# One summed bias row instead of eight, a two-slot input ring and wider broadcast tiles in a fused layernorm, attention and expert-FFN kernel

## The chip, the cores and the metric

The kernel runs on one Trainium2 chip, as one program on all eight of its cores. Each core takes two of the sixteen sequences (a sequence has 2048 tokens of 1024 numbers) and computes them with no exchange between cores. The time of a run is the device time of the slowest core, in microseconds (us). The profile shows one execution, on the slowest of its cores.

## The reference, cut to what matters

```python
xn = _layernorm(x)
s  = attention(xn)              # 16 heads; keys and values from a strided 3-tap convolution of xn
# expert FFN, every expert for every token:
h = gelu(einsum('nd,edh->neh', xf, w1) + b1)          # 8 experts, 1024 -> 2048
y = einsum('neh,ehd->ned', h, w2) + b2                # 2048 -> 1024, one bias row b2[e] per expert
out = (y * norm_g[:, None, None]).sum(axis=1)         # sum over the experts, one factor per token
g = silu(out)
return x + s * g
```

Because the factor norm_g belongs to the token and not to the expert, the eight bias rows b2[e] enter the result only as their sum.

## The kernel before, in words

All instructions are recorded by `emit` (line 147), in program order, with the tiles (`Buf` objects) that each reads and writes; `body` (line 711) then hands each engine its own instructions in that order, with a wait where a tile was last written or read by another engine. Each engine works strictly through its list. DMAs are issued from two lists, that of SyncE (SP) and that of GpSimd (POOL). In each list the DMAs take two semaphores in turn, and a DMA is issued only after the one before it on its semaphore, two places back in the list, has landed.

**Prepass.** The weights come in f32. GpSimd loads them in pieces of 1 MB (bf16) into `attn_o` and `qt_sb` in turn, converting them on the way, and writes each piece back to DRAM as bf16: 8 pieces for the four attention matrices (`awb`), then for each of the 8 experts 4 pieces of w1 (`w1b`) and 4 of w2 (`w2b`). Lines 253 and 255 are these loads and stores. Ahead of them, lines 259 and 261 load the b2 table, 8 rows, into `qt_sb` and write it to DRAM as bf16 (`b2b`).

**For each sequence b** (two per core):

1. Layernorm, 16 tiles of 128 tokens. L343 loads a tile into one of three slots `xt` (SP's list); L346 (VectorE) sums it; L349 (ScalarE) squares it and sums the squares, and its elementwise result, which nobody reads, goes into `xntm`; some 128x1 operations follow; L370 (VectorE) writes the normalised tile into `xntm`; L378 (TensorE) transposes it in 8 pieces, L382 (ScalarE) evicts them to `xn`, and the gate (L298 to L331) computes norm_g. For b = 0, L390 then copies all of x to the output in DRAM, 16 MB.
2. Convolution on VectorE (L396 to L409), then keys (L426) and values (L441), with the weights from L413 and L416 in `W1H` and `W2H`.
3. For each half Hh of the sequence (1024 tokens): the expert FFN, called a pass here, so that there are four passes in all; then attention for that half (L564 to L657), and the product with the gate, added into the output by DMA (L670).

**A pass** goes over 8 experts e, over two halves uh of the hidden dimension, and over two blocks tsub of 512 tokens. For each (e, uh), SP loads 2 MB into `W1H` (L460), once the last matmul that reads the old content is done, and 2 MB into `W2H` (L465). Both are single buffers. For each tsub there are 64 matmuls of L480 (8 groups of 8, each of 512 columns), each group evicted with Gelu by ScalarE (L487) into `regA`; then 64 matmuls of L509: 4 token tiles by 2 output halves, in `pC` and `pD` in turn, 8 matmuls in each, and each group is added to the accumulator `yb` by VectorE (L530, or copied there first by L525). Where uh is 1, each group gets a ninth matmul, L516: a weight of one row (`onesB`, 1x128 ones) times the expert's bias row `rowA` (1x512), which adds the bias to all 128 tokens. `rowA` is loaded anew for each expert (L471). In the last (e, uh), L540 (ScalarE) applies Silu with the factor norm_g.

```python
stop=(uc == 7 and uh == 0))
if uh == 1:
    last = e.matmul(py[:, :], onesB[0:1, :],
                    rowA[0:1, ocn * 512:(ocn + 1) * 512],
                    start=False, stop=True)
```

**In attention**, for each of 8 pairs of heads, ScalarE computes reciprocals of the softmax sums (L619, L623), TensorE broadcasts them over 128 partitions (L628, L630), ScalarE evicts the broadcast into a tile `RB` (L635), and VectorE multiplies the two heads' outputs by it (L639, L643).

Of the kernel before, what the change touches and what calls it, by code (L numbers as in the profile page):

```python
# [8 lines left out]
F32 = mybir.dt.float32  # L9
BF16 = mybir.dt.bfloat16  # L10
AF = mybir.ActivationFunctionType
ALU = mybir.AluOpType
# [20 lines left out]
def build_program(seq=2048, bpc=2, debug=False):  # L33
# [42 lines left out]
    with ExitStack() as es:  # L76
# [10 lines left out]
        xt_sl = [sb(f"xt{i}", [128, D], F32) for i in range(3)]  # L87
# [4 lines left out]
        RB = [sb(f"RB{i}", [128, 512], BF16) for i in range(2)]  # L92
        sg_sl = [sb(f"sg{i}", [128, 512], F32) for i in range(2)]
        recips = sb("recips", [1, 2 * 512], BF16)
        rtmp = sb("rtmp", [1, 512], F32)
        onesF = sb("onesF", [1, 128], F32)
        onesB = sb("onesB", [1, 128], BF16)
        selA = sb("selA", [1, 128], BF16)
# [16 lines left out]
        lnst = sb("lnst", [128, 3, 8], F32)  # L115
# [61 lines left out]
        bXT = [Buf(f"xt{i}") for i in range(3)]  # L177
        bTM = [Buf("tm0"), Buf("tm1")]
# [4 lines left out]
        bJ8 = Buf("junk8"); bRT = Buf("rtmp")  # L183
        bONE = Buf("onesF"); bONEB = Buf("onesB"); bSelA = Buf("selA"); bSelB = Buf("selB"); bID = Buf("ident")
# [28 lines left out]
        emit('vector', lambda e: e.memset(onesB[:, :], 1.0), writes=[bONEB])  # L213
        emit('vector', lambda e: e.memset(epsc[:, 0:1], EPS_LN), writes=[bEPS])
# [33 lines left out]
        def prepass(src_ap, dst_ap, wide=False):  # L248
# [39 lines left out]
        for b in range(bpc):  # L288
# [47 lines left out]
            def sl(i, j):  # L336
                return lnst[:, i % 3, j:j + 1]
            for i in range(NT):
                s = i % 3
                sm = i % 2  # L340
# [8 lines left out]
                emit('scalar', (lambda s, sm, i: lambda e: e.activation(  # L349
                        out=xn_tm[sm][:, :], in_=xt_sl[s][:, :], func=AF.Square,  # L350
                        accum_out=sl(i, 1)))(s, sm, i),
                     reads=[bXT[s]], writes=[bTM[sm], bLN])
# [17 lines left out]
                emit('vector', (lambda s, sm, i: lambda e: e.tensor_scalar(  # L370
                        out=xn_tm[sm][:, :], in0=xt_sl[s][:, :], scalar1=sl(i, 2),
                        scalar2=sl(i, 6), op0=ALU.subtract, op1=ALU.mult))(s, sm, i),
                     reads=[bXT[s], bLN], writes=[bTM[sm]])
                for cc in range(8):
                    p = cc % 2
                    pslot = trslot[p]
                    pbuf = [bS1a, bS1b][p]
                    emit('tensor', (lambda sm, cc, pslot: lambda e: e.transpose(  # L378
                            pslot, xn_tm[sm][:, cc * 128:(cc + 1) * 128], identS[:, :]))(
                                sm, cc, pslot),  # L380
                         reads=[bTM[sm], bID], writes=[pbuf])
# [73 lines left out]
            for Hh in range(NHALF):  # L455
                ht0 = Hh * HALF

                for e_i in range(NE):
                    for uh in range(2):
# [10 lines left out]
                        if uh == 1:  # L470
                            emit('sync', (lambda e_i: lambda e: e.dma_start(  # L471
                                    out=rowA[:, :], in_=d_b2b[e_i:e_i + 1, :]))(e_i),
                                 writes=[bRowA], extra=[ev_b2p])
                        for tsub in range(NCH):
# [25 lines left out]
                            for tl in range(4):  # L500
                                tg = tsub * 4 + tl
                                for ocn in range(2):
                                    py, pyb = [(pC, bpC), (pD, bpD)][ocn]
                                    def ymm(e, tl=tl, ocn=ocn, py=py, e_i=e_i,
                                            uh=uh, tsub=tsub):
# [14 lines left out]
                                        return last  # L520
                                    rd = [bA, bW2] + ([bONEB, bRowA] if uh == 1 else [])
# [253 lines left out]
```

How the kernel before makes its waits and increments, by code:

```python
        def body(eng, name):  # L711
            for (e, ws, fn, sem, evv) in items:
                if e != name:
                    continue
                for (s, v) in ws:
                    nv = rank[id(s)][v] * unit[id(s)]
                    key = (name, id(s))
                    if hw.get(key, -1) >= nv:
                        continue
                    hw[key] = nv
                    eng.wait_ge(s, nv)
                ins = fn(eng)
                if ins is not None and sem is not None \
                        and evv in waited.get(id(sem), ()):
                    ins.then_inc(sem, unit[id(sem)])
```

## Time and profile before

| | us |
|---|---|
| median of the two runs | 6428.39 |
| the two runs | 6230.22 and 6626.56 |
| the profiled execution | 6232.87 |
| its span on the slowest core (core 1) | 6231.2 |
| TensorE busy, of that span | 5037.3 (81%) |
| ScalarE busy | 1701.2 (27%) |
| VectorE busy | 1020.5 (16%) |

The profiled execution stands within 3 us of the lower of the two runs; the median is the mean of one run at that level and one far above it. Times in the trace are counted from the start of the span. A duration such as "379 ns" of one matmul contains its way through the array; matmuls follow each other faster than that, so how long a group takes is read from the starts in the timeline. PEld are TensorE's weight loads, SPq and POOLq the DMAs that SP and POOL issue.

### The profile page before, as it was taken

To read this page: it belongs to the slowest core of one execution; us is meant where nothing else is said; L and a number is where in the kernel's file an instruction comes from. 1 tells how busy PE (TensorE), PEld (TensorE's weight loads), DVE (VectorE), ACT (ScalarE), POOL (GpSimd) and SP (SyncE) were. 2 spreads that over 40 slices of the span, in tenths; PEclk is the share of its full clock that TensorE was granted. 3 is DMA by queue.
4 is the path that set the end of the run, shared out by engine and by line. 5 is a ranking of instruction groups with operands and counts; after the bars stand their busy time and mean duration, and the time that the engine had idled before them with its cause. 6 is when DMAs were issued, how large, how long until landed. Compare 5 with 4: busy or idle time off the path is not lost.

```text
span 6231.2 us, 62563 instructions; the slowest of 8 cores (6201.1 to 6231.2 us)
## 1 busy us (share of the span) xinstructions
PE 5037.3 (81%) x21220; PEld 1926.7 (31%) x21220; DVE 1020.5 (16%) x1618; ACT 1701.2 (27%) x2645; POOL 177.4 (3%) x218
## 2 busy tenths in 40 slices
PE   1189999995689999986633999999866999999766
PEld 0033344431134444431111344444211344444211
DVE  2211111110011111110023211111100111111100
ACT  4111111135421111134533111111444111111444
POOL 1010110100000000000000000000000000000000
PEclk9999999995689999995655999999865999999765
DMA  8988889830122221220021112121110222222011
GB/s 158 174 184 191 206 196 209 200 104 0 27 54 68 68 75 61 79 67 6 9 44 50 62 65 82 55 81 57 52 27 3 79 68 68 68 68 76 33 14 14
DMA packets 240175, 499.19 MB, mean 80 GB/s; under 512 B 8020, under 2 KB 49108, under 8 KB 239620
## 3 DMA queue, kind: packets, MB, share of 16 engines
q1 hardware_dynamic: 151268, 327.32, 16.8%
q0 software_dynamic: 88608, 167.87, 14.8%
q8 instruction: 189, 3.10, 0.2%
q14 instruction: 110, 0.90, 0.1%
HBM read 478.45 MB, written 109.07 MB: 94 GB/s over the span
## 4 chain that ended last, share of the span: by engine, by line
PE 71%; DMA 10%; ACT 9%; issue 4%; DVE 3%; another core or an unknown queue 2%; POOL 0%; ACTq 0%; DVEq 0%; POOLq 0%; SPq 0%
PE pSC L480 25%; PE pC L509 14%; PE pD L509 14%; PE pSC L583 3%; ACT Xt L595 3%; DMA attn_o<-w 3%; DMA qt<-w 2%; PE pC L607 2%; PE pC L611 2%; PE pD L607 1%; DMA W2H<-w2b 1%; ACT regA L487 1%; DMA out<-sg 1%; ACT recips L623 1%
## 5 line engine op out<-in xcount | busy, mean ns | idle before, releaser
L480 PE MATMUL pSC<-xn,W1H 128*128 128x512 bf16 x8192 | 1790.9, 379 | 9.7 <-DMA W1H<-w1b 5.6
L487 ACT ACTIVATE regA<-pSC,b1Ts 128x512 bf16<-128x512 f32 x1024 | 703.7, 687 | 3100.5 <-PE pSC L480 3099.7
L509 PE MATMUL pC<-W2H,regA 128*128 128x512 bf16 x4096 | 976.7, 381 | 174.6 <-ACT regA L487 140.9
L480 PEld LDWEIGHTS pSC<-xn,W1H 128*128 128x128 bf16 x8192 | 795.5, 98 | 978.1 <-issue 28.9
L509 PE MATMUL pD<-W2H,regA 128*128 128x512 bf16 x4096 | 973.8, 381 | 0.0
L530 DVE SCALAR_TENSOR_TENSOR yb<-pC,yb 128x512 f32<-128x512 f32 x480 | 331.9, 692 | 2451.5 <-PE pC L516 1347.9
L509 PEld LDWEIGHTS pC<-W2H,regA 128*128 128x128 bf16 x4096 | 377.0, 98 | 689.7 <-issue 284.3
L509 PEld LDWEIGHTS pD<-W2H,regA 128*128 128x128 bf16 x4096 | 380.6, 98 | 485.4 <-issue 65.3
L607 PE MATMUL pC<-Xt,vpx 128*65 128x512 bf16 x256 | 147.2, 575 | 375.4 <-ACT Xt L595 293.6
L530 DVE SCALAR_TENSOR_TENSOR yb<-pD,yb 128x512 f32<-128x512 f32 x480 | 332.0, 692 | 611.9 <-PE pD L516 361.5
L595 ACT ACTIVATE Xt<-pSC 128x1024 bf16<-128x1024 f32 x256 | 262.1, 1024 | 469.4 <-PE pSC L587 469.4
L378 PE MATMUL pSC<-identS,xntm 128*128 128x128 bf16 x256 | 63.9, 266 | 296.4 <-DVE xntm L370 261.1
L599 ACT ACTIVATE Xt<-pSC 128x1024 bf16<-128x1024 f32 x256 | 260.4, 1017 | 0.0
L639 DVE TENSOR_TENSOR attn_o<-pC,RB 64x512 bf16<-64x512 f32 x64 | 43.7, 683 | 1318.9 <-PE pSC L587 811.7
L587 PE MATMUL pSC<-qt,kf 64*128 64x512 bf16 x512 | 252.3, 592 | 0.0
L583 PE MATMUL pSC<-qt,kf 64*128 64x512 bf16 x512 | 252.2, 592 | 0.0
L607 PEld LDWEIGHTS pC<-Xt,vpx 128*65 128x65 bf16 x256 | 32.6, 127 | 588.4 <-issue 588.4
L670 POOL DMA_DIRECT2D out<-sg x64 | 54.3, 848 | 4896.2 <-DVE sg L664 4893.9
L607 PE MATMUL pD<-Xt,vpx 128*65 128x512 bf16 x256 | 147.2, 575 | 11.9 <-ACT Xt L599 11.6
L611 PE MATMUL pD<-Xt,vpx 128*65 128x512 bf16 x256 | 153.1, 598 | 0.0
L611 PE MATMUL pC<-Xt,vpx 128*65 128x512 bf16 x256 | 152.9, 597 | 0.0
L628 PE MATMUL pE<-recips,selA 1*128 1x512 bf16 x64 | 37.0, 578 | 130.8 <-ACT recips L623 130.8
(125 smaller groups left out, 2051.2 us busy)
## 6 DMA issues: line engine op xcount, KB each, us to landing
W1H<-w1b SPq DMA_DIRECT2D x64, 2048.0 KB
W2H<-w2b SPq DMA_DIRECT2D x64, 2048.0 KB
attn_o<-w POOLq DMA_DIRECT2D x32, 1024.0 KB, 14.9
qt<-w POOLq DMA_DIRECT2D x32, 1024.0 KB, 13.3
xt<-x SPq DMA_DIRECT2D x32, 512.0 KB
w1b<-attn_o POOLq DMA_DIRECT2D x16, 1024.0 KB, 6.3
w1b<-qt POOLq DMA_DIRECT2D x16, 1024.0 KB, 7.6
w2b<-attn_o POOLq DMA_DIRECT2D x16, 1024.0 KB, 8.0
```

The costliest lines, as they stand in the source:

```text
L378: emit('tensor', (lambda sm, cc, pslot: lambda e: e.transpose(pslot, xn_tm[sm][:, cc * 128:(cc + 1) * 128], identS[:, :]))(sm, cc, pslot), ...
L480: e.matmul(ph, W1H[:, cc, uc * 128:(uc + 1) * 128], xn[:, cc, t0:t0 + 512], start=(cc == 0), stop=(cc == 7))
L487: lambda e: e.activation(out=regA[:, uc, tsub * 512:(tsub + 1) * 512], in_=ph, func=AF.Gelu, bias=b1T[:, uh * 8 + uc, e_i:e_i + 1])
L509: last = e.matmul(py[:, :], regA[:, uc, c0:c0 + 128], W2H[:, uc, ocn * 512:(ocn + 1) * 512], start=(uc == 0), stop=(uc == 7 and uh == 0))
L530: return e.scalar_tensor_tensor(out=yb[:, tg, ocn * 512:(ocn + 1) * 512], in0=py[:, :], scalar=1.0, in1=yb[:, tg, ocn * 512:(ocn + 1) * 51 ...
L583: e.matmul(pSC0[:, col], kf[0:64, pr2, kcc * 128:(kcc + 1) * 128], qt_sb[0:64, pr2, :], start=True, stop=True)
L587: last = e.matmul(pSC1[:, col], kf[64:128, pr2, kcc * 128:(kcc + 1) * 128], qt_sb[64:128, pr2, :], start=True, stop=True)
L595: emit('scalar', (lambda kp: lambda e: e.activation(out=Xt[0][:, :], in_=pSC0[:, :], func=AF.Exp, scale=SCALE_ATT))(kp), reads=[bS0a, bS0b ...
L599: emit('scalar', (lambda kp: lambda e: e.activation(out=Xt[1][:, :], in_=pSC1[:, :], func=AF.Exp, scale=SCALE_ATT))(kp), reads=[bS1a, bS1b ...
L607: e.matmul(pav[0:65, :], vpx[:, 2 * kp, h * 65:(h + 1) * 65], Xt[hp][:, 0:512], start=(kp == 0), stop=False)
L611: return e.matmul(pav[0:65, :], vpx[:, 2 * kp + 1, h * 65:(h + 1) * 65], Xt[hp][:, 512:1024], start=False, stop=(kp == NKP - 1))
L623: emit('scalar', (lambda hp: lambda e: e.activation(out=recips[0:1, hp * 512:(hp + 1) * 512], in_=rtmp[:, :], func=AF.Exp, scale=-1.0))(hp ...
```

## The change

Four edits, made together.

- **b2.** The store of b2 to DRAM (L261) and the loads of `rowA` (L471) are gone. Instead the b2 table, once loaded into `qt_sb`, is summed over its 8 rows by two matmuls with a weight of 8x1 ones (`ones8`), and ScalarE evicts the two halves of the sum into `rowA`, all ahead of the layernorm. The ninth matmul of a group is kept only where e is 7 and uh is 1.
- **Input ring.** `xt` has two slots instead of three, and the small statistics tile goes from three sets of columns to two.
- **Squares.** The unread elementwise result of the squaring goes into a tile of its own, `junk`, instead of `xntm`.
- **RB** is f32 instead of bf16.

```diff
-        xt_sl = [sb(f"xt{i}", [128, D], F32) for i in range(3)]
+        xt_sl = [sb(f"xt{i}", [128, D], F32) for i in range(2)]
-        RB = [sb(f"RB{i}", [128, 512], BF16) for i in range(2)]
+        RB = [sb(f"RB{i}", [128, 512], F32) for i in range(2)]
+        junk = sb("junk", [128, D], BF16)
+        ones8 = sb("ones8", [8, 1], BF16)
...
-        ev_b2p = emit('gpsimd', lambda e: e.dma_start(out=d_b2b[:, :],
-                                                      in_=qfl[0:NE, 0:D]),
-                      reads=bQT)
+        for hf in range(2):
+            emit('tensor', (lambda hf: lambda e: e.matmul(
+                    pC[:1, 0:512], ones8[:, :],
+                    qfl[0:NE, hf * 512:(hf + 1) * 512],
+                    start=True, stop=True))(hf),
+                 reads=bQT + [bONE8], writes=[bpC])
+            emit('scalar', (lambda hf: lambda e: e.activation(
+                    out=rowA[0:1, hf * 512:(hf + 1) * 512], in_=pC[:1, 0:512],
+                    func=AF.Identity))(hf),
+                 reads=[bpC], writes=[bRowA])
...
             for i in range(NT):
-                s = i % 3
-                sm = i % 2
+                s = i % 2
...
-                        out=xn_tm[sm][:, :], in_=xt_sl[s][:, :], func=AF.Square,
-                        accum_out=sl(i, 1)))(s, sm, i),
-                     reads=[bXT[s]], writes=[bTM[sm], bLN])
+                        out=junk[:, :], in_=xt_sl[s][:, :], func=AF.Square,
+                        accum_out=sl(i, 1)))(s, i),
+                     reads=[bXT[s]], writes=[bJ, bLN])
...
-                        if uh == 1:
-                            emit('sync', (lambda e_i: lambda e: e.dma_start(
-                                    out=rowA[:, :], in_=d_b2b[e_i:e_i + 1, :]))(e_i),
-                                 writes=[bRowA], extra=[ev_b2p])
...
+                                    addb2 = (e_i == NE - 1 and uh == 1)
...
-                                                stop=(uc == 7 and uh == 0))
-                                        if uh == 1:
+                                                stop=(uc == 7 and not addb2))
+                                        if addb2:
...
-                                    rd = [bA, bW2] + ([bONEB, bRowA] if uh == 1 else [])
+                                    rd = [bA, bW2] + ([bONEB, bRowA] if addb2 else [])
```

**TensorE, inside expert 0 of the first pass.** Before, one block of 512 tokens with uh = 1 (`pC` and `pD` are the two output halves, `regA` the activations):

```order
L480 MATMUL pSC0<-xn,W1H 128x512 x64
L509 MATMUL pC<-W2H,regA 128x512 x8
L516 MATMUL pC<-rowA,onesB 128x512
L509 MATMUL pD<-W2H,regA 128x512 x8
L516 MATMUL pD<-rowA,onesB 128x512
L509 MATMUL pC<-W2H,regA 128x512 x8
```

In the changed kernel (its L484 and L514 are L480 and L509 of before), at the same place:

```order
L484 MATMUL pSC0<-xn,W1H 128x512 x64
L514 MATMUL pC<-W2H,regA 128x512 x8
L514 MATMUL pD<-W2H,regA 128x512 x8
L514 MATMUL pC<-W2H,regA 128x512 x8
L514 MATMUL pD<-W2H,regA 128x512 x8
```

The one-row matmul between the groups is gone; there are 512 of them in the program before and 64 after.

**GpSimd, at the start of its list,** the end of the small loads and the first pieces of the prepass. Before:

```order
L259 DMA qt<-b 8x1024
L261 DMA b2b<-qt 8x1024
L253 DMA attn_o<-qwT 128x8x512
L255 DMA awb<-attn_o 128x8x512
L253 DMA qt<-qwT 128x8x512
```

After:

```order
L261 DMA qt<-b 8x1024
L255 DMA attn_o<-qwT 128x8x512
L257 DMA awb<-attn_o 128x8x512
L255 DMA qt<-qwT 128x8x512
```

The store between the b2 load and the first piece is gone. On TensorE and ScalarE the two summing matmuls and their evictions stand ahead of the first layernorm tile.

## Rows read from the trace of the kernel before

**Rows 1.** The page: busy tenths of TensorE and DMA in 40 slices of 156 us.
```profile
PE   1189999995689999986633999999866999999766
...
DMA  8988889830122221220021112121110222222011
```

**Rows 2.** Windows: busy us of PE, PEld, DVE, ACT, POOL (x instructions), PEclk, DMA share, GB/s.
```profile
632.00:1346.00 714.00, 676.94 (x3007) 285.82 (x3005) 126.54 (x183) 131.23 (x190) 67.76 (x83) 0.99 0.83 192
1786.00:2731.00 945.00, 907.80 (x4069) 385.15 (x4070) 170.76 (x247) 175.51 (x255) 0.84 (x1) 1.00 0.21 70
3142.00:3146.00 4.00, 3.67 (x9) 1.15 (x9) 0.18 (x1) 0.00 (x0) 0.00 (x0) 0.50 0.00 0
```

**Rows 3.** Timeline of PE in the second pass: start us, us, instruction, count.
```profile
1949.18 1.89 PE L509 MATMUL pC<-W2H,regA 128*128 128x512 bf16 x8 [1.09 <-ACT regA L487]
1950.91 1.89 PE L509 MATMUL pD<-W2H,regA 128*128 128x512 bf16 x8
...
1980.49 1.90 PE L509 MATMUL pD<-W2H,regA 128*128 128x512 bf16 x8
1982.33 0.39 PE L516 MATMUL pD<-rowA,onesB 1*128 1x512 bf16 x1
1982.64 1.90 PE L509 MATMUL pC<-W2H,regA 128*128 128x512 bf16 x8
```

**Rows 4.** Line L516: idle time ahead of it (us, times), by what ended it.
```profile
  issue: 218.2, 512
```

**Rows 5.** Waits of PE from 1800 to 2700 us: total us, times, longest.
```profile
PE pC L509 <- ACT regA L487: 34.8, 29, 1.5
```

**Rows 6.** Timeline of SP in the first pass: issues of W2H.
```profile
631.92 0.36 SPq L465 DMA_DIRECT2D W2H<-w2b  x1
...
1256.16 0.36 SPq L465 DMA_DIRECT2D W2H<-w2b  x1
```

**Rows 7.** Timeline of POOL: issues of the prepass.
```profile
11.15 0.51 POOL L261 DMA_DIRECT2D b2b<-qt  x1 [2.38 <-DMA qt<-b]
11.65 0.96 POOL L253 DMA_DIRECT2D attn_o<-qwT  x1
...
290.00 0.90 POOL L255 DMA_DIRECT2D w1b<-qt  x1 [123.87 <-DMA qt<-w]
...
625.48 0.76 POOL L255 DMA_DIRECT2D w2b<-qt  x1 [18.57 <-DMA qt<-w]
...
1240.67 0.76 POOL L255 DMA_DIRECT2D w2b<-qt  x1 [12.20 <-DMA qt<-w]
```

**Rows 8.** The page, DMA issues: count, KB each, median us from issue to landing.
```profile
w2b<-qt POOLq DMA_DIRECT2D x16, 1024.0 KB, 7.2
```

**Rows 9.** Line L426, the keys: idle time ahead of it (us, times).
```profile
  DMA W1H<-awb: 86.7, 1
```

**Rows 10.** Timeline, layernorm of b = 0: L370 of tiles 12 and 13, SP's copy of x.
```profile
164.49 1.17 DVE L370 TENSOR_SCALAR xntm<-xt,lnst 128x1024 bf16<-128x1024 f32 x1 [0.79 <-ACT lnst L367]
...
166.21 1.49 SPq L390 DMA_DIRECT2D out<-x  x1
...
177.14 0.81 DVE L370 TENSOR_SCALAR xntm<-xt,lnst 128x1024 bf16<-128x1024 f32 x1 [0.79 <-ACT lnst L367]
```

**Rows 11.** Timeline, layernorm of b = 1: a tile's L370, and L346 two tiles later.
```profile
3255.72 0.81 DVE L370 TENSOR_SCALAR xntm<-xt,lnst 128x1024 bf16<-128x1024 f32 x1 [0.79 <-ACT lnst L367]
...
3276.14 1.22 DVE L346 TENSOR_REDUCE lnst<-xt 128x1 f32<-128x1024 f32 x1
```

**Rows 12.** Groups by line: busy us, mean ns of one, then idle time ahead.
```profile
L639 DVE TENSOR_TENSOR attn_o<-pC,RB 64x512 bf16<-64x512 f32 x64 | 43.7, 683 | 1318.9 <-PE pSC L587 811.7 <-ACT RB L635 507.2
...
L635 ACT ACTIVATE RB<-pE 128x512 bf16<-128x512 f32 x64 | 38.2, 597 | 86.0 <-PE pE L630 86.0
...
L619 ACT ACTIVATE rtmp<-pC 1x512 f32<-1x512 f32 x64 | 37.8, 590 | 23.3 <-PE pC L611 23.0
...
L664 DVE TENSOR_TENSOR sg<-pF,yb 128x512 f32<-128x512 f32 x32 | 22.1, 692 | 86.3 <-DMA out<-sg 45.6 <-PE pF L657 35.9 <-PE pE L657 4.9
```

More of the change, by code:

```diff
@@ L114, in build_program @@
         ng = sb("ng", [128, NT], F32)
-        lnst = sb("lnst", [128, 3, 8], F32)
+        lnst = sb("lnst", [128, 2, 8], F32)
         gst = sb("gst", [128, 2, 8], F32)
@@ L176, in build_program @@
         bW1 = Buf("W1H"); bW2 = Buf("W2H"); bA = Buf("regA")
-        bXT = [Buf(f"xt{i}") for i in range(3)]
-        bTM = [Buf("tm0"), Buf("tm1")]
+        bXT = [Buf("xt0"), Buf("xt1")]; bTM = [Buf("tm0"), Buf("tm1")]
         bQT = [Buf(f"qt{i}") for i in range(8)]
@@ L182, in build_program @@
         bSG = [Buf("sg0"), Buf("sg1")]; bREC = Buf("recips")
-        bJ8 = Buf("junk8"); bRT = Buf("rtmp")
-        bONE = Buf("onesF"); bONEB = Buf("onesB"); bSelA = Buf("selA"); bSelB = Buf("selB"); bID = Buf("ident")
+        bJ = Buf("junk"); bJ8 = Buf("junk8"); bRT = Buf("rtmp")
+        bONE = Buf("onesF"); bONEB = Buf("onesB"); bONE8 = Buf("ones8"); bSelA = Buf("selA"); bSelB = Buf("selB"); bID = Buf("ident")
         bGW = Buf("gw"); bB1T = Buf("b1T"); bQB = Buf("qb"); bKB = Buf("kb")
@@ L213, in build_program @@
         emit('vector', lambda e: e.memset(onesB[:, :], 1.0), writes=[bONEB])
+        emit('vector', lambda e: e.memset(ones8[:, :], 1.0), writes=[bONE8])
         emit('vector', lambda e: e.memset(epsc[:, 0:1], EPS_LN), writes=[bEPS])
@@ L336, in sl @@
             def sl(i, j):
-                return lnst[:, i % 3, j:j + 1]
+                return lnst[:, i % 2, j:j + 1]
             for i in range(NT):
-                s = i % 3
-                sm = i % 2
+                s = i % 2
                 t0 = brow + i * 128
@@ L348, in build_program @@
                      reads=[bXT[s]], writes=[bLN])
-                emit('scalar', (lambda s, sm, i: lambda e: e.activation(
-                        out=xn_tm[sm][:, :], in_=xt_sl[s][:, :], func=AF.Square,
-                        accum_out=sl(i, 1)))(s, sm, i),
-                     reads=[bXT[s]], writes=[bTM[sm], bLN])
+                emit('scalar', (lambda s, i: lambda e: e.activation(
+                        out=junk[:, :], in_=xt_sl[s][:, :], func=AF.Square,
+                        accum_out=sl(i, 1)))(s, i),
+                     reads=[bXT[s]], writes=[bJ, bLN])
                 emit('vector', (lambda i: lambda e: e.tensor_scalar(
@@ L369, in build_program @@
                      reads=[bLN], writes=[bLN])
[L370 to L373, printed above, removed]
+                emit('vector', (lambda s, i: lambda e: e.tensor_scalar(
+                        out=xn_tm[s][:, :], in0=xt_sl[s][:, :], scalar1=sl(i, 2),
+                        scalar2=sl(i, 6), op0=ALU.subtract, op1=ALU.mult))(s, i),
+                     reads=[bXT[s], bLN], writes=[bTM[s]])
                 for cc in range(8):
@@ L377, in build_program @@
                     pbuf = [bS1a, bS1b][p]
[L378 to L381, printed above, removed]
+                    emit('tensor', (lambda s, cc, pslot: lambda e: e.transpose(
+                            pslot, xn_tm[s][:, cc * 128:(cc + 1) * 128], identS[:, :]))(
+                                s, cc, pslot),
+                         reads=[bTM[s], bID], writes=[pbuf])
                     emit('scalar', (lambda i, cc, pslot: lambda e: e.activation(
@@ L503, in build_program @@
                                     py, pyb = [(pC, bpC), (pD, bpD)][ocn]
+                                    addb2 = (e_i == NE - 1 and uh == 1)
                                     def ymm(e, tl=tl, ocn=ocn, py=py, e_i=e_i,
-                                            uh=uh, tsub=tsub):
+                                            uh=uh, tsub=tsub, addb2=addb2):
                                         last = None
```

## The prediction

> **What bounds the kernel now.** I began with the slices. TensorE stands at 9 of 10 through each of four long stretches, the passes of the expert FFN, and falls to 3 to 8 between them, in attention. DMA is at 8 to 9 of 10 for the first 1400 us and at 1 to 2 from there on [rows 1]. So passes 2 to 4 should be bound by TensorE, while in the first pass two things are close to their limit, TensorE and the prepass, which converts the weights by DMA. The windows say the same: 945 us of the second pass have 907.80 us of TensorE, a granted clock of 1.00 and a DMA share of 0.21; 632 to 1346 us, in the first pass, have 676.94 of 714 us and a DMA share of 0.83 [rows 2].
>
> Next the waits. In the second pass TensorE waits only for the Gelu of the last group, 1.2 us each time (34.8 us in 29 waits) [rows 5]; no weight load is late. What TensorE is given to do is then what the pass costs. The timeline shows how long each kind of group takes. Without the ninth matmul a group starts 1950.91 - 1949.18 = 1.73 us after the one before it, so 0.216 us for each of 8 matmuls. With it the distance is 1982.64 - 1980.49 = 2.15 us [rows 3]. The bias matmul thus costs 0.42 us, twice the time of its 512 columns: it starts 1.84 us into the group instead of 1.73, and the next group starts 0.31 us behind it. The row of L516 tells why: before each of its 512 weight loads that queue stood idle for 0.43 us, with nothing in the profile to wait for [rows 4]; the load is not hidden behind a running matmul as those of L509 are.
>
> **b2, passes 2 to 4.** A pass has 8 experts x 2 blocks x 8 groups = 128 bias matmuls with uh = 1; the last expert keeps 16. So 112 go in each pass. After the change these groups are the same as those that uh = 0 has already, and those cost 1.73 us. Gain: 3 x 112 x 0.42 = 141 us. I look for what is late next. Each load of W1H has, with uh = 1, the time of one wait and eight groups to land in; that shrinks from 1.2 + 8 x 2.15 = 18.4 us to 15.0 us, which is what it has already with uh = 0, where TensorE waits for no DMA in these passes [rows 5]. VectorE needs 0.69 us for a result of that size (L664) [rows 12] and has 1.73. So nothing takes it back, and I count all 141 us.
>
> **b2, the first pass.** Here it is the prepass that decides. An expert costs TensorE 512 x 0.216 + 4 x 1.2 = 115.4 us, plus 16 x 0.42 = 6.7 us of bias: 122 us, and 115 after the change. The prepass delivers more slowly. The store that W2H of expert 2 needs is issued at 625.48 and lands about 7.2 us later [rows 7, 8], at 632.7; SP issues that load at 631.92 [rows 6], that is, as soon as it can. For expert 7 the store is issued at 1240.67 and lands at about 1247.9; SP issues the load at 1256.16. So TensorE lags by only 8.3 us there, after five experts for which the prepass took 616 us, 123 us each. A TensorE at 115 us catches up and waits. Of the 47 us that the 112 matmuls take, the pass can give back those 8.3 us, and what the prepass itself gains.
>
> The prepass starts earlier: the store of b2 waited 2.38 us and took 0.51 us to issue [rows 7], and the first piece can now go right behind the b2 load. That is 2.9 us. Sum for the first pass: 8.3 + 2.9 = 11 us. The bounds are 0 and 47 us on the side of gain; the loss comes with the ring.
>
> The two summing matmuls and their evictions replace nothing. They stand ahead of the first transposes and of the first squaring, at about 11 us, when the b2 load has landed. Two matmuls and two evictions one after the other, 2 x (0.4 + 0.6) us, may delay the first tile by up to 2 us. I take 0. The 32 loads of `rowA` and one store leave SP's and POOL's lists; they are 2 KB each, and nobody is shown waiting for them: 0, and below nothing only by less than 0.5 us of issue each, beside TensorE's work.
>
> **Input ring.** With two slots tile i + 2 can be loaded when L370 of tile i is done. In b = 1 that is at 3256.53, and L346 needs the tile at 3276.14 [rows 11]: 19.6 us for 512 KB, more than the 15 us or so in which W1H gets 2 MB. So layernorm itself keeps its pace of 12 us for each tile: 0. But SP's list stands behind the last load. The copy of x is issued at 166.21, as soon as L370 of tile 12 ends at 165.66; now it has to wait for tile 13, at 177.95 [rows 10]: 12.3 us later. It matters, since the keys wait 86.7 us for a W1H that is queued with that copy [rows 9], so the first pass starts about 12 us later. I take 0 for it all the same: a pass that is paced by the prepass can lose its first 12 us and arrive at the same time, and the prepass, which stands still for 123.87 us beside the copy [rows 7], gets 12 us more of work done ahead of it. Bounds: 0 and 12 us of loss. In b = 1 no copy follows.
>
> **Squares into `junk`.** L349 is in ScalarE's list behind the evictions of the tile before, so it never waited for `xntm`. 0.
>
> **RB in f32.** L635 takes 597 ns with a bf16 result, L619 590 ns with an f32 one, both from PSUM; L639 takes 683 ns with a bf16 factor, L664 692 ns with an f32 one [rows 12]. 64 x 0.01 us is nothing. Bounds: 0.1 us either way in the serial chain that closes each pair of heads, so 6 us.
>
> **Sum.** 6232.9 (the profiled execution, 1.7 us over its span) - 141 - 11 = 6081; I say 6080. The lower of the two runs before was 6230; the median of 6428 is the mean of that and a far higher one, so the forecast is to be held against about 6231 (2.4% less).
>
> **The rivals.**
>
> *A: the first pass gives back all of its 47 us.* This needs a prepass that runs faster when TensorE does. Against it: the DMA share is already 0.83 [rows 2]. 6232.9 - 4 x 112 x 0.42 = 6045.
>
> *B: only the columns are saved.* The 0.2 us by which the bias matmul is dearer than its columns may be the cost of closing a group, which appears elsewhere once the matmul is gone. Then 336 x 0.216 = 73 us, and 6232.9 - 73 - 11 = 6149. Against it: with uh = 0 groups close without it at 1.73 us [rows 3]. The Trainium skill prices it this way: by "TensorE: Matmul & The Clock Gate", Part 2, on the gap between back-to-back matmuls, one of 512 columns costs about 216 ns at full clock whatever the rows of its weight. The trace agrees for L509 (0.216) and not for L516 (0.42), so I go by the trace.
>
> *C: the late copy of x comes through.* The first pass starts 12 us later and catches nothing up, its gain is lost, and RB costs its 6 us: 6232.9 - 141 + 12 + 6 = 6110, without RB's 6104. For it: the 86.7 us wait lies on the path. Against it: the slower prepass.
>
> *D, the other side: the clock.* Without the bias matmuls the FFN is one dense stream. If the granted clock fell to the lower level (0.50, 1.2 GHz) for parts of it, a matmul would take 3.67/9 = 0.41 us instead of 907.80/4069 = 0.22 [rows 2]. The gain of 152 us is gone with 152/0.19 = 800 of the 16,384 FFN matmuls at that level; with one in eight of them (2048) the time is 6080 + 389 = 6469, 4% slower. Against it: the half of each expert with uh = 0 is such a stream already, and the second pass shows a granted clock of 1.00. The skill's page speaks for it: the same page, Part 1, says that dense matmuls on three or more cores of a die take the die to 13/16 of the full clock. The trace has eight cores in the same passes and shows 1.00 [rows 2], so it does not agree.
>
> **How the numbers follow.** Forecast 0.72, A 0.06, B 0.08, C 0.11, D 0.03. The range goes from near A, 6050, to 6128, which is C with 0.3% of the time for the spread between executions; B and D are left out. A change of 2% is about what a measurement of this kernel can tell from none; it lies at 6233 - 125 = 6108. Faster by more: the forecast, A and half of C, 0.83. Within 2%: B, half of C and a third of D, 0.15. Slower: 0.02.
>
> **What would show it.** Right: in passes 2 to 4 all groups 1.73 us apart except in the last expert, each pass 47 us shorter; in the first pass new waits of TensorE for W2H, issued when the store of the prepass lands, about 1245 us for expert 7; the copy of x at about 178 us. Wrong: groups further apart than 1.73 us, waits for W1H in the later passes, L346 waiting for `xt`, or a clock below 1.00 in a pass.

## The result and the profile after

| | before | changed kernel |
|---|---|---|
| median of all runs of the comparison | 6604.21 us (10 runs) | 6094.23 us (11 runs) |
| lowest | 6230.22 us | 6074.86 us |
| profiled execution | 6232.87 us | 6099.79 us |
| its span, slowest core | 6231.2 us (core 1) | 6098.3 us (core 0) |

The ratio of the changed kernel to the one before is 0.9712, 95% interval 0.9668 to 0.9756: 2.9% faster. The medians of all runs cannot be divided by each other, since in more of the runs of before than of the changed kernel one die, four of the eight cores, ran at a lower clock for part of the time; the ratio here and below leaves such runs out, and so do the times given with a ratio. Two later comparisons of the same two kernels gave 0.9779 (0.965 to 0.9907) and 0.9746 (0.9733 to 0.9759). In the last and tightest one, before took 6230 to 6245 us and the changed kernel 6072 to 6085 us; the means are 6237 and 6079, 158 us apart.

The forecast was 6080 us, in a range of 6050 to 6128, faster by 2.4%. The median, 6094 us, lies in that range and the sign is right, and the 158 us of the tightest comparison stand near the 152 us of the sum. The term for passes 2 to 4 is right. The two terms of the first pass, what it keeps of the time saved and what the ring costs, are both too small and point in opposite directions. Where the total comes out right, it does so because they cancel; in the profiled execution they did not, and the gain there is 133 us.

**Passes 2 to 4.** A pass can be measured from the first 16 matmuls of the hidden layer (L480, after the change L484) to the last group of 16. The timeline of TensorE before, then of the changed kernel (start us, us, instruction, count):

```profile
1781.84 3.63 PE L480 MATMUL pSC<-xn,W1H 128*128 128x512 bf16 x16
...
2731.86 3.63 PE L480 MATMUL pSC<-xn,W1H 128*128 128x512 bf16 x16
```
```profile
1794.52 3.63 PE L484 MATMUL pSC<-xn,W1H 128*128 128x512 bf16 x16
...
2696.77 3.63 PE L484 MATMUL pSC<-xn,W1H 128*128 128x512 bf16 x16
```

950.0 us have become 902.3: 47.8 less. Passes 3 and 4, read in the same way, give 47.7 and 47.9. The distance of two groups inside the pass, where uh is 1 and [rows 3] had 2.15 us:

```profile
1984.20 1.89 PE L514 MATMUL pC<-W2H,regA 128*128 128x512 bf16 x8 [1.20 <-ACT regA L491]
1985.92 1.89 PE L514 MATMUL pD<-W2H,regA 128*128 128x512 bf16 x8
1987.65 1.89 PE L514 MATMUL pC<-W2H,regA 128*128 128x512 bf16 x8
```

It is 1.73 us now. The bias matmul is left 64 times, with the same idle time of 0.42 us ahead of each weight load (line L521; us, times; compare [rows 4]):

```profile
  issue: 27.1, 64
```

Nothing has taken the time back. TensorE's waits from 1800 to 2700 us, the answer to [rows 5]:

```profile
PE pC L514 <- ACT regA L491: 36.8, 31, 1.3
```

**The first pass** went differently. Its first and last 16 matmuls of the hidden layer on the slowest core, before and then in the changed kernel:

```profile
357.45 3.63 PE L480 MATMUL pSC<-xn,W1H 128*128 128x512 bf16 x16
...
1346.29 3.63 PE L480 MATMUL pSC<-xn,W1H 128*128 128x512 bf16 x16
```
```profile
370.77 3.63 PE L484 MATMUL pSC<-xn,W1H 128*128 128x512 bf16 x16
...
1360.42 3.63 PE L484 MATMUL pSC<-xn,W1H 128*128 128x512 bf16 x16
```

It took 989.7 us instead of 988.8: on this core nothing is left of the 47.8 us of bias matmuls. TensorE's waits in the changed kernel from 340 to 1420 us, which hold the pass:

```profile
PE pC L514 <- DMA W2H<-w2b: 54.7, 10, 15.4
...
PE pSC L484 <- DMA W1H<-w1b: 22.5, 11, 5.3
```

That is 77 us of waiting for weights, where before it was 33.7 and 5.6 in the same stretch: 38 us more. Windows (columns as in [rows 2]):

```profile
632.00:1346.00 714.00, 633.72 (x2838) 279.26 (x2837) 122.11 (x177) 122.33 (x178) 66.44 (x81) 0.96 0.83 186
1799.00:2744.00 945.00, 906.53 (x4164) 403.17 (x4161) 177.08 (x256) 195.21 (x282) 0.05 (x1) 1.00 0.23 76
```

In the same 714 us of the first pass, at the same DMA share of 0.83, TensorE ran 2838 instead of 3007 matmuls; 88 of the 3007 were bias matmuls, so some 80 fewer of the others were done. SP's load of W2H for expert 7 now follows straight upon the store of the prepass that it needs, as foreseen, but late. GpSimd's store and SP's load:

```profile
1261.04 0.76 POOL L257 DMA_DIRECT2D w2b<-qt  x1 [13.15 <-DMA qt<-w]
```
```profile
1266.91 0.36 SPq L473 DMA_DIRECT2D W2H<-w2b  x1
```

The forecast had 1245 us for the load. But the stores of the prepass account for a smaller part of the waiting. Only two waits of this core, 12.5 and 15.4 us at experts 5 and 7, stand behind a load that was issued as soon as its store had landed. The other 49 of the 77 us stand behind loads that were issued some 8 us or more after it, and that took longer than the 15 us or so that TensorE left them. One of them, W2H for expert 2 with uh = 1: GpSimd's last store that it needs, SP's load, and TensorE:

```profile
634.76 0.76 POOL L257 DMA_DIRECT2D w2b<-qt  x1 [17.84 <-DMA qt<-w]
```
```profile
680.61 0.36 SPq L473 DMA_DIRECT2D W2H<-w2b  x1
```
```profile
698.65 3.57 PE L514 MATMUL pC<-W2H,regA 128*128 128x512 bf16 x8 [3.76 <-DMA W2H<-w2b]
702.02 2.96 PE L514 MATMUL pD<-W2H,regA 128*128 128x512 bf16 x8
704.82 1.89 PE L514 MATMUL pC<-W2H,regA 128*128 128x512 bf16 x8
```

The load was issued 46 us after the store and TensorE could go on 18 us later. The same rows show a second price of a wait. After 3.76 us of idling the next two groups start 3.37 and 2.80 us apart instead of 1.73, and the granted clock there is at its lower level, 0.50 (1.2 GHz):

```profile
699.00:702.00 3.00, 3.00 (x8) 1.03 (x7) 0.00 (x0) 0.00 (x0) 1.48 (x2) 0.50 0.02 3
```

Of the 47.8 us saved and the 0.8 us by which the pass is longer, 38 are the additional waiting for weights. That leaves some 11 us, which we have by subtraction only. The lower level of the clock is where they can have gone: the granted clock stood at 0.50 for 68 us of the pass instead of 31, part of that time with TensorE waiting. All nine stretches at that level on this core began during a wait or within some 1 us behind one.

On this core, the slowest, the first pass ended 14 us later than on the slowest core of before (1360.4 against 1346.3): 13.3 us of that is a later start. With 47.8 + 47.7 + 47.9 = 143.4 us gained in the later passes and 3.6 us in attention and layernorm, stages that differ by as much from core to core within one execution, the spans differ by 6231.2 - 6098.3 = 132.9 us.

**The ring.** SP's copy of x, behind L378 (L370 of before) of tile 13, and the wait of the keys (L434), the answers to [rows 10] and [rows 9]. The first two rows are from the timeline, the third is from the line's own view:

```profile
178.91 0.81 DVE L378 TENSOR_SCALAR xntm<-xt,lnst 128x1024 bf16<-128x1024 f32 x1 [0.79 <-ACT lnst L375]
...
180.23 1.25 SPq L398 DMA_DIRECT2D out<-x  x1
```
```profile
  DMA W1H<-awb: 97.5, 1
```

The copy is issued 14 us later and the keys wait 11 us longer. Layernorm kept its pace; L354 (L346 of before) comes 20 us after the L378 of two tiles back, as in [rows 11]:

```profile
3245.51 0.81 DVE L378 TENSOR_SCALAR xntm<-xt,lnst 128x1024 bf16<-128x1024 f32 x1 [0.79 <-ACT lnst L375]
...
3265.57 1.22 DVE L354 TENSOR_REDUCE lnst<-xt 128x1 f32<-128x1024 f32 x1
```

**RB in f32** changed neither operation, the answer to [rows 12]:

```profile
L644 DVE TENSOR_TENSOR attn_o<-pC,RB 64x512 bf16<-64x512 f32 x64 | 43.7, 683 | 1319.4 <-PE pSC L592 809.5 <-ACT RB L640 509.9
...
L640 ACT ACTIVATE RB<-pE 128x512 f32<-128x512 f32 x64 | 38.2, 597 | 86.3 <-PE pE L635 86.3
```

### The profile page after: what moved, and what is told of

It is laid out like the page before. It is cut to its first block, busy times and chain, and to the rows that moved or that the text cites. A ratio compares the mean times of both kernels' runs of the same rounds, so it can differ in the third digit from the quotient of the medians.

```text
span 6098.3 us, 61593 instructions; the slowest of 8 cores (6047.4 to 6098.3 us)
## 1 busy us (share of the span) xinstructions
PE 4858.8 (80%) x20774; PEld 1925.3 (32%) x20774; DVE 1020.8 (17%) x1619; ACT 1702.1 (28%) x2647; POOL 177.5 (3%) x217
## 4 chain that ended last, share of the span: by engine, by line
PE 61%; DMA 18%; ACT 9%; issue 5%; DVE 3%; another core or an unknown queue 2%; POOL 1%; ACTq 0%; DVEq 0%; POOLq 0%; SPq 0%
PE pSC L484 22%; PE pC L514 12%; PE pD L514 11%; DMA qt<-w 8%; DMA attn_o<-w 7%; PE pSC L588 4%; ACT Xt L600 3%; PE pC L612 2%; PE pC L616 2%; PE pD L612 2%; ACT recips L628 1%; DMA out<-sg 1%; PE pD L616 1%; ACT rtmp L624 1%
## 5 line engine op out<-in xcount | busy, mean ns | idle before, releaser
L484 PE MATMUL pSC<-xn,W1H 128*128 128x512 bf16 x8192 | 1796.2, 380 | 26.6 <-DMA W1H<-w1b 22.5
L514 PE MATMUL pC<-W2H,regA 128*128 128x512 bf16 x4096 | 977.5, 382 | 194.2 <-ACT regA L491 139.5
L484 PEld LDWEIGHTS pSC<-xn,W1H 128*128 128x128 bf16 x8192 | 800.9, 98 | 1002.0 <-issue 45.2
L514 PE MATMUL pD<-W2H,regA 128*128 128x512 bf16 x4096 | 972.9, 381 | 0.0
L514 PEld LDWEIGHTS pC<-W2H,regA 128*128 128x128 bf16 x4096 | 391.5, 98 | 712.7 <-issue 269.1
L514 PEld LDWEIGHTS pD<-W2H,regA 128*128 128x128 bf16 x4096 | 399.8, 98 | 488.5 <-issue 17.0
```

The costliest lines, as they stand in the source:

```text
L484: e.matmul(ph, W1H[:, cc, uc * 128:(uc + 1) * 128], xn[:, cc, t0:t0 + 512], start=(cc == 0), stop=(cc == 7))
L514: last = e.matmul(py[:, :], regA[:, uc, c0:c0 + 128], W2H[:, uc, ocn * 512:(ocn + 1) * 512], start=(uc == 0), stop=(uc == 7 and not addb2))
```

## What the other cores show

The prediction read one core, the slowest. The other seven stood differently. Below, for each core, the time at which SP loads `awb[0]` into W1H (which is when the last matmul on W1H of the first pass is done), and the lag at expert 7: how long after the landing of the store that it needs (its issue plus 7 us) the load of W2H is issued. A lag near 0 means that TensorE has caught up with the prepass, a large one that the weights lay ready long before they were asked for. All are read from SP's and POOL's timelines.

| core | 0 | 1 | 2 | 3 | 4 | 5 | 6 | 7 |
|---|---|---|---|---|---|---|---|---|
| before: first pass done, us | 1353 | 1361 | 1355 | 1337 | 1340 | 1348 | 1338 | 1344 |
| before: lag | 22 | 9 | 33 | 22 | 22 | 24 | 36 | 36 |
| changed: first pass done, us | 1375 | 1330 | 1318 | 1331 | 1346 | 1329 | 1339 | 1323 |
| changed: lag | -1 | 1 | -1 | 0 | 17 | 4 | 8 | 12 |

Before, only core 1 was near the prepass; the others had 22 to 36 us to catch up, not 8.3. After, five of the eight are within 5 us of it. On the mean of the cores the pass, measured as above, fell from 975 to 953 us, so that 22 of the 47.8 us were kept, and it started 11 us later (369 instead of 358). The two give 11 us, the difference of the means of the first row, 1347, and of the third, 1336. It is the number of the forecast, but made of two others, 22 and -11, where the forecast had 11 and 0: that the numbers agree is luck. The metric is the slowest core, and from the earliest to the latest the cores lay 57 us apart instead of 24.

The cores differ in how long they waited for weights in the pass: 32 to 49 us on seven of them, 77 on core 0. Here, too, little of it is the prepass's pace as such: on cores 4 to 7 no wait at all stands behind a load that was issued as soon as its store had landed, and they waited 38 to 46 us. What the prepass does is above all to load the DMA, so that the weights take longer than the time TensorE leaves them; e6 and e7 below separate the two.

## The experiments

Where no ratio is given, there were too few comparable runs for one, and the profiled execution is used.

**e1: the b2 edit alone.** The changed kernel with its three other edits taken back:

```diff
-        xt_sl = [sb(f"xt{i}", [128, D], F32) for i in range(2)]
+        xt_sl = [sb(f"xt{i}", [128, D], F32) for i in range(3)]
...
-        RB = [sb(f"RB{i}", [128, 512], F32) for i in range(2)]
+        RB = [sb(f"RB{i}", [128, 512], BF16) for i in range(2)]
...
-                        out=junk[:, :], in_=xt_sl[s][:, :], func=AF.Square,
+                        out=xn_tm[sm][:, :], in_=xt_sl[s][:, :], func=AF.Square,
```

> Only the b2 edit; three xt slots, squares into xntm and RB in bf16 as before. Theory T (b2 is the whole change, the prepass paces the first pass, the later copy of x costs nothing): the time of the changed kernel within 5 us, ratio to before 0.971; passes 2 to 4 each 47 us shorter than before; the first pass starts where it did before (358 us, mean of the cores) and ends where it does in the changed kernel (1326 us, mean of the cores). Rival C (the 12 us by which the two-slot ring delays the copy of x come through): 12 us faster than the changed kernel, first pass ending at 1314 us.

Measured: 6097.23 us in the profiled execution, set by cores 6 and 7 (6084 and 6096 us, at a mean granted clock of 0.863 against 0.875 on the others). Cores 0 to 5 took 6010 to 6033 us, where those of the changed kernel took 6047 to 6098. Their first pass was done at 1283 to 1310 us instead of 1318 to 1375. Passes 2 to 4 are as in the changed kernel. That speaks for theory C, but one execution with two odd cores is a weak witness; e9 repeats it.

**e2: the three other edits alone,** the kernel before with e1's lines the other way round.

> The other three edits without the b2 edit: two xt slots, squares into junk, RB in f32; the ninth matmul stays in all 512 groups. Theory T: passes 2 to 4, both attention stages and the layernorm of b = 1 as before within 1 us each; the first pass starts 11 us later and, paced by the prepass, ends 0 to 5 us later; the time within 5 us of before, ratio 1.000 to 1.001. Rival C: first pass ends 12 us later, ratio 1.002, and up to 6 us more in attention if RB in f32 costs 0.1 us each.

Measured: no ratio, since each of the five runs had four or all cores at a lower clock. In the profiled execution cores 4 to 7 can be used (granted clock 0.88; the others 0.84 to 0.85). Their spans are 6223 to 6233 us, against 6201 to 6217 before. Their first pass was done at 1353 to 1362 us, mean 1358, against 1338 to 1348, mean 1343: 15 us later. From there to the end of the second pass they took 1384 to 1385 us, before 1380 to 1384. SP's timeline on core 4, e2 and then before:

```profile
177.98 1.38 SPq L391 DMA_DIRECT2D out<-x  x1
...
1358.65 0.37 SPq L496 DMA_DIRECT2D W1H<-awb  x1
```
```profile
165.57 0.63 SPq L390 DMA_DIRECT2D out<-x  x1
...
1339.64 0.37 SPq L495 DMA_DIRECT2D W1H<-awb  x1
```

So on these cores, which lag behind the prepass, the delay of the copy comes through in full, and theory T falls: it had expected 0 to 5 us. Squares and RB cost nothing that shows beside the few us by which the cores differ. What the delay costs a core that has caught up with the prepass, as core 1 had, e2 does not show.

**e3: the bias matmul with a weight of 128 rows.** Three edits to the kernel before:

```diff
+        ones128 = sb("ones128", [128, 128], BF16)
...
-        rowA = sb("rowA", [1, D], BF16)
+        rowA = sb("rowA", [128, D], BF16)
...
-                                                py[:, :], onesB[0:1, :],
-                                                rowA[0:1, ocn * 512:(ocn + 1) * 512],
+                                                py[:, :], ones128[:, :],
+                                                rowA[:, ocn * 512:(ocn + 1) * 512],
```

> The kernel before, with the bias matmul on a weight of 128 rows: ones of 128x128, times a bias tile of 128 rows of which row 0 is the bias and the rest zeros. Same 512 matmuls, same columns, same result. Theory T (the 0.42 us come from a one-row weight whose load is not hidden behind the matmul ahead of it): a group with bias starts 9 x 0.216 = 1.94 us after the one before, not 2.15; passes 2 to 4 each 128 x 0.21 = 27 us shorter; the first pass up to 11 us; 6230 - 81 - 8 = about 6140, ratio 0.985. Rival (the extra 0.2 us belong to the ninth matmul or to the closing of a group, whatever the rows): still 2.15 us, ratio 1.00.

Measured: ratio 0.9843 (0.9808 to 0.9878), 6118 to 6141 us; 0.985 and 6140 were expected. The timeline of TensorE in the second pass:

```profile
1945.71 1.89 PE L512 MATMUL pD<-W2H,regA 128*128 128x512 bf16 x8
1947.44 0.38 PE L519 MATMUL pD<-rowA,ones 128*128 128x512 bf16 x1
1947.66 1.89 PE L512 MATMUL pC<-W2H,regA 128*128 128x512 bf16 x8
```

A group with its bias now takes 1947.66 - 1945.71 = 1.95 us, nine times 0.216. The idle time ahead of the weight loads of this matmul (line L519; us, times) was 218.2 us before [rows 4]:

```profile
  issue: 0.7, 3
```

The same matmul, 128 times the products and the same columns, costs half of what the one-row form does, and nothing is left over for the closing of a group. That decides against rival B. Since the weight and the other operand both went from 1 row to 128, e3 alone doesn't tell which of the two matters; the idle time speaks for the weight.

**e4: the changed kernel again.**

> The changed kernel unaltered, as the yardstick on the same chip. Both theories: ratio to before 0.971, 6075 to 6100 us; passes 2 to 4 about 902 us from the first to the last L484 group of 48, against 950 before. What it tells: whether the late first pass of the slowest core (ending at 1365 us against 1307 to 1335 on the others) belongs to core 0 or moves from run to run. If it is contention for DMA that differs by run, another core is last or none.

Measured: ratio 0.9779 (0.965 to 0.9907). In the profiled execution cores 0 and 1 were last (6116 and 6123 us) and core 5 first (6025); the first pass was done at 1303 to 1397 us, median 1328. But this is no witness for contention: cores 0 and 1 waited only 19 and 17 us for weights, and lagged 87 and 103 us behind the prepass at expert 7. They were late because their granted clock stood at 0.81 for some 500 us of the execution, most of it in the first pass (mean 0.862 and 0.863, the others 0.873 to 0.878). That the late core moves is shown by the first comparison: in the nine executions of the changed kernel there in which no core's mean granted clock was under 0.868, the slowest core is each of 0, 1, 2, 3, 5, 6 and 7 at least once.

**e5 and e6: the prepass cut down,** in the kernel before and in the changed one. The weights of experts 1 to 7 are left out, each expert computes with those of expert 0:

```diff
-        for e_i in range(NE):
+        for e_i in range(1):
             for uq in range(4):
...
-                                in_=d_w1b[e_i, :, uh * 1024:(uh + 1) * 1024]
+                                in_=d_w1b[0, :, uh * 1024:(uh + 1) * 1024]
...
-                                in_=d_w2b[e_i, uh * 1024:(uh + 1) * 1024, :]
+                                in_=d_w2b[0, uh * 1024:(uh + 1) * 1024, :]
```

> The kernel before with the prepass of expert 0 alone; every expert then loads expert 0's bf16 weights (same sizes, other values), so after some 400 us no prepass runs beside the first pass. Left out: the weights of experts 1 to 7. Theory T (the first pass is held by DMA in part): it becomes as long as the others, 950 us from the first group of 16 to the last of 48, instead of about 980; time 6231 - 35 = about 6195.

> The changed kernel cut in the same way (weights of experts 1 to 7 left out). Theory T: the first pass takes 902 us, like the others, instead of about 960, so without the prepass it gives back all of its 47 us; it starts 12 us later than in e5 because of the ring. e5 minus e6 = 4 x 47.6 - 12 = 178 us, against 130 to 150 for the full kernels; e6 at about 6030. Rival (the prepass has nothing to do with the shortfall of the first pass): e5 minus e6 stays at 130 to 150 us.

Measured in the profiled executions: spans 6198.8 and 6023.5 us, 175.3 apart; 178 was expected, and the full kernels are 132.9 apart. The timelines of TensorE, first and last group of 16 in the first pass, e5 and then e6:

```profile
351.36 3.63 PE L480 MATMUL pSC<-xn,W1H 128*128 128x512 bf16 x16
...
1308.05 3.63 PE L480 MATMUL pSC<-xn,W1H 128*128 128x512 bf16 x16
```
```profile
371.97 3.63 PE L484 MATMUL pSC<-xn,W1H 128*128 128x512 bf16 x16
...
1274.74 3.63 PE L484 MATMUL pSC<-xn,W1H 128*128 128x512 bf16 x16
```

956.7 and 902.8 us. Without the prepass beside it the changed first pass is as short as the others and waits for no load on this core; e5 kept one wait of 5.4 us at expert 0. So the shortfall of the first pass is the prepass's doing, whether by its pace or by the DMA that it takes. The eight cores of e6 are done with the first pass at 1283 to 1290 us, so the wide spread of the full kernel is its doing as well. The later start is in full in the end here too: over the cores the first pass is done 34 us earlier in e6, 48 gained and 14 lost.

**e7: the copy of x after the first pass,** in the changed kernel.

```diff
-            if b == 0:
-                ev_xcopy = emit('sync',
-                                lambda e: e.dma_start(out=d_out[:, :], in_=d_x[:, :]),
-                                writes=[bOUT])
...
                         out=W2H[:, :, :], in_=d_awb[3].rearrange("(c p) o -> p c o", p=128)),
                      writes=[bW2], extra=ev_aw[3])
+                if b == 0 and Hh == 0:
+                    ev_xcopy = emit('sync',
+                                    lambda e: e.dma_start(out=d_out[:, :], in_=d_x[:, :]),
+                                    writes=[bOUT])
```

> The changed kernel with the 16 MB copy of x issued after the first pass, behind the load of awb[3] into W2H, instead of behind the layernorm. Theory C (the first pass starts when the copy ends, so its place is worth microseconds on the path): the first pass starts at about 305 instead of 368 us and the prepass is 120 us further on; it ends at about 1225 instead of 1330; time about 5980, ratio 0.957. Theory T as in the prediction (the prepass paces the first pass and the total DMA work is fixed): the same end, since the prepass gains the 120 us too. Rival (DMA work only moves, and the copy then delays attention's output): 6090, ratio 0.971.

Measured: ratio 0.9615 (0.9589 to 0.9642), 5992 to 6003 us, some 80 us under the changed kernel. SP's timeline on the slowest core:

```profile
306.03 0.36 SPq L468 DMA_DIRECT2D W2H<-w2b  x1
```
```profile
1265.97 0.36 SPq L494 DMA_DIRECT2D W1H<-awb  x1
1284.32 0.36 SPq L555 DMA_DIRECT2D W2H<-awb  x1
1284.77 0.65 SPq L560 DMA_DIRECT2D out<-x  x1
```

The first pass starts at 306 us here, and is done at 1237 to 1266 us on the eight cores instead of 1318 to 1375. The lag at expert 7 is 60 to 87 us: the prepass paces no core any more. TensorE still waits for loads that share the DMA with it, on this core (290 to 1420 us):

```profile
PE pC L509 <- DMA W2H<-w2b: 22.5, 7, 4.9
PE pSC L479 <- DMA W1H<-w1b: 14.6, 6, 5.9
```

These are 37 us that the pace of the prepass has no part in; on the other cores it is 17 to 36, mean 28, where the changed kernel had a mean of 45. The expected end of the pass, 1225 us, was missed by 26 us on the mean of the cores (1251), and the time by 12 to 23 us. The copy now runs beside attention, where the DMA is at 0 to 3 of 10 otherwise [rows 1], and delays nothing: no instruction waits for it, and GpSimd's first DMA into the output is issued at 1471.72 us, 187 us behind it.

**e8: no bias matmul at all,** on e1 with e7's late copy. The sum of b2 is broadcast to 128 rows once, and VectorE adds it where it copied the first group:

```diff
-        ones8 = sb("ones8", [8, 1], BF16)
+        ones8 = sb("ones8", [8, 128], BF16)
...
-                                    addb2 = (e_i == NE - 1 and uh == 1)
+                                    addb2 = False
...
-                                            return e.tensor_copy(
-                                                out=yb[:, tg, ocn * 512:(ocn + 1) * 512],
-                                                in_=py[:, :])
+                                            return e.scalar_tensor_tensor(
+                                                out=yb[:, tg, ocn * 512:(ocn + 1) * 512],
+                                                in0=py[:, :], scalar=1.0,
+                                                in1=rowA[:, ocn * 512:(ocn + 1) * 512],
+                                                op0=ALU.mult, op1=ALU.add)
```

> e7's late copy on e1 (three xt slots, squares and RB as before), and no bias matmul at all: the b2 table is summed and broadcast to 128 rows once (weight of 8x128 ones), and VectorE adds it where it copied the first group into yb (L525 of before). 64 more bias matmuls of 0.42 us go. Theory T: L525's place takes 0.69 us as before and stays hidden, passes 2 to 4 each 16 x 0.42 = 6.7 us shorter than in e7, time 20 to 27 us below e7, about 5955, ratio 0.953.

Measured: ratio 0.9588 (0.9548 to 0.9627), 5972 to 5988 us; profiled executions 5980.29 against 6003.10 us of e7. The addition costs what the copy did (692 ns each):

```profile
L526 DVE SCALAR_TENSOR_TENSOR yb<-pC,rowA 128x512 f32<-128x512 f32 x32 | 22.1, 692 | 152.2 <-PE pC L510 152.2
```

The expected 5955 us and 0.953 were missed, since they were reckoned from an e7 at 5980. The intervals of e7 and e8 overlap, so the step of 17 to 23 us is likely but not shown by the times. The profiles bear it out: from the end of the first pass to the end of the program the cores took 4706.6 us on average instead of 4728.4, 22 less, where 20 were expected of passes 2 to 4. It is the fastest version of the study, 4.1% under before and about 100 us under the changed kernel.

**e9 and e10: e1 and the changed kernel side by side,** five rounds each.

> e1 once more, beside the changed kernel on one chip, to price the ring and the copy of x. Theory C (the copy issued 12 us later comes through in the first pass): the first pass starts 12 us earlier than in e10 and ends 12 to 25 us earlier (median of the cores, copy-to-end seen at the W1H load of awb[0]); time 6065 to 6080, 12 us or more under e10. Theory T of the prediction (a prepass-paced first pass absorbs it): same end, same time within 5 us.

> The changed kernel again, partner of e9. Ratio to before 0.972 to 0.978; median of the cores' first pass ends at the W1H load of awb[0] at 1328 to 1331 us. Theory C: e9 ends at 1305 to 1318; theory T: e9 at the same 1330.

Measured: ratios 0.9742 (0.9726 to 0.9759) and 0.9746 (0.9733 to 0.9759). In the profiled executions, 6060.56 and 6084.89 us, the first pass is done at 1294 to 1326 us, median 1311, and at 1304 to 1351, median 1333. On core 4, SP's timeline, e9 and then e10:

```profile
166.78 0.64 SPq L399 DMA_DIRECT2D out<-x  x1
...
1308.13 0.36 SPq L500 DMA_DIRECT2D W1H<-awb  x1
```
```profile
177.87 0.66 SPq L398 DMA_DIRECT2D out<-x  x1
...
1336.38 0.36 SPq L499 DMA_DIRECT2D W1H<-awb  x1
```

The profiles put the ring at 22 to 24 us; the ratios put it at 3 us, with some 13 either way, and the means of the four runs behind each, 6072.6 and 6078.6 us, lie 6 us apart. Both kernels have cores that have caught up with the prepass (lag under 5 us: six of eight in e9, four of eight in e10), and there a later start need not count; cores with a large lag, up to 43 us in e10, should pay it, as those of e2 did. What the ring costs the slowest core of the full kernel stays open, between 0 and about 24 us. e10 is also a second profile of the changed kernel. The mean of its first-pass ends is 1329 us, 18 under the 1347 of before, and its slowest core is done at 1351, 10 us ahead of core 1 of before. The 14 us lost on the slowest core are thus those of one execution.

## Why the prediction was right or wrong, point by point

The step that failed is the sum for the first pass: "the pass can give back those 8.3 us, and what the prepass itself gains", with the ring's late copy taken as 0. It let TensorE wait for one thing only, the stores of the prepass, read that slack on one core, and then let the same pacing absorb the ring. In its place the runs show a pass that kept 22 us of the 47.8 (mean of the cores; 30 in e10) and started 11 us later. It waited mostly for loads whose store had long landed, and on the slowest core of the profiled execution it ended 14 us later instead of 11 us earlier.

- *b2, passes 2 to 4, 141 us:* right, 143.4 us. The price of 0.42 us is shown to hang on the one-row form (e3), and not only the columns (rival B) were saved. Its reason, a weight load that is not hidden, fits the idle time ahead of the load, 218.2 us with one row and 0.7 with 128.
- *b2, the first pass, 11 us gained by the pace of the prepass:* the direction is right (TensorE does catch up, and without the prepass, in e6, all 48 us are kept), the mechanism only in part. "TensorE lags by only 8.3 us there" was read on one core; the other seven lagged by 22 to 36 us. And the prediction asked only when a load is issued, not how long it takes. It had reckoned that the time W1H has to land in shrinks to 15.0 us, but used that only for the later passes, where no load is late; beside the prepass, loads took more than that, and 49 of the 77 us of waiting on the slowest core, and all of it on cores 4 to 7, are of that kind. Nor did the sum contain the lower clock behind such waits, which is where some 11 us on the slowest core can have gone.
- *The ring costs nothing, since a paced pass absorbs the late copy:* wrong as a rule. e2 and e6 show 14 to 15 us coming through in full where the prepass does not hold TensorE back, and before the change all cores but one were of that sort. For the slowest core of the changed kernel the runs do not settle it. Rival C, given 0.11, describes the profiled execution well: it had the first pass 12 us later and 6104 us without RB's part, against 14 us and 6100. It does not describe the tightest comparison, where the changed kernel took 6079 us.
- *The prepass itself starts 2.9 us earlier:* the first piece was issued at 9.47 instead of 11.65 us, so 2.2; nothing later is seen to depend on it.
- *Squares, RB, the two summing matmuls: nothing:* right within what the runs resolve. RB's two operations take 597 and 683 ns as before, and on its usable cores e2 is within some 3 us of before outside the first pass (mean).
- *Rival A (the first pass gives back all 47 us):* no, except without a prepass (e6). *Rival D (the clock):* not as it was put; the granted clock is 1.00 in the second pass. But "a clock below 1.00 in a pass" was named as a sign of being wrong, and the first pass shows one: 0.96 from 632 to 1346 us, against 0.99 before [rows 2]. It fell behind waits, not in the dense stream.
- *The level:* the changed kernel was expected 2.4% under 6231 us. In the tightest comparison it was 2.5% (0.9746). The first one, with 2.9%, rests on three runs of before, of 6230, 6277 and 6302 us, and its interval of 0.9668 to 0.9756 just misses 6080/6231 = 0.9758. That the total fits so well is owed to two errors in the first pass that cancel.

## What to carry to other kernels

A matmul that adds a bias through a weight of one row costs more than its columns say; look at the distance of the groups in the timeline with and without it, and if it must stay, give the weight 128 rows, or add the bias where the result is evicted anyway. Before counting on slack against a transfer, read it on every core: here the slowest core had 9 us and the others 22 to 36. And ask two things of each load that shares the DMA with other traffic, when it can be issued and how long it takes against the time that the faster engine will leave it. A large copy that nobody needs yet, issued ahead of the loads that start the main work, is the first thing to move; here that was worth half as much again as the whole change.

## What the runs showed of the hardware that was not expected

- A 512-column matmul with a weight of 1 row takes 0.42 us of a dense stream of 128-row ones, with 128 rows 0.216 us (e3).
- While the 16 MB copy ran, a prepass load issued about 1 us ahead of it on the other queue held GpSimd's next store back for 123 us, in both kernels, where the waits before it were of 14 to 15 us: beside the copy that load made hardly any progress. Moving the copy shifted the start of the first pass by 64 us (mean of the cores, 369 to 305).
- A wait can cost more than itself. After 3.76 us without a matmul the granted clock was 0.50, and the next two groups of 8 started 3.37 and 2.80 us apart instead of 1.73.
- Eight cores whose first passes ended within 7 us of each other without the prepass (e6, 1283 to 1290 us) ended up to 57 us apart beside it, and which one came last changed from execution to execution.
